# Constant matmuls on TensorE ahead of q, k, v and of two rounds of transpositions

## The chip, the cores and the metric

The kernel runs on the 8 cores of one Trainium2 chip as one program per core: four batch entries, and two cores for each of them, one for each half of its 1024 tokens. The cores do not talk to each other. The time is device microseconds of the slowest core, from one launch.

## The reference

The model is a "macaron" layer on x of shape (4, 1024, 256): half a local feed-forward module, a causal attention, and the local module again.

```python
def reference(...):
    x = L0_attn_x
    x = x + 0.5 * _L0_ffn_ref(_layernorm(x), wqkv, q_scale, k_scale, wo, ln_g, ln_b, w1, b1, w2, b2)
    x = x + _L0_attn_ref(_layernorm(x), Wq, Wk, Wv, Wo, q_norm_w, k_norm_w)
    x = x + 0.5 * _L0_ffn_ref(_layernorm(x), ...)
    return x
```

`_L0_ffn_ref` has two layers (DEPTH 2). Each one shifts half of its channels by one token, and then computes:

```python
    qkv = h @ wqkv                                    # 256 -> 3 * 512
    q = l2norm(q) * qs;  k = l2norm(k) * ksc          # 8 heads of 64
    q, k = rotary_xpos(q, k)
    o = local_attention(q, k, v)                      # window 128: own block and the one before
    x = x + o @ wo
    h = layernorm(shift_token(x)) * lg + lb
    a, g = jnp.split(h @ w1 + b1, 2, axis=-1)         # 2 * 682
    x = x + (a * gelu(g)) @ w2 + b2
```

## The kernel before

Tokens are cut into tiles of 128. A core works through three phases that overlap at their borders: `ffn1` (8 tiles, 2 layers), `attn`, `ffn2`. Within a phase the work of a tile is cut into stages. For the start of `ffn1`, where the change lies, they are: X and XN (layer norm of the input tile, on DVE and POOL), H (TensorE transposes the tile; ScalarE copies the rounded high part `ffn_hT_hi`, DVE the rest `ffn_hT_lo`), A1 (18 matmuls of 128x512 that give v, q and k; ScalarE copies v and squares q and k, DVE sums the squares and applies the rotation), AN (POOL raises the sums to the power -1/2 and scales q and k into `ffn_qk_tok`), A2 (8 transpositions of `ffn_qk_tok`; ScalarE and DVE split them into `ffn_qA`, `ffn_qB`, `ffn_kA`), S (four times two matmuls of rough scores into `ffn_s_ps`, of which DVE takes the maxima `ffn_top`), M (transposes the maxima), C and PV (exact scores, softmax, weighted v) and the rest of the layer. Between them stand the weight pieces: WD is a DMA into the staging room (its queue is SP), WS the split of a piece into a high part on ScalarE (`ffn_wqkv_hi`, `ffn_wo_hi`, `ffn_w_hi`, line 971) and a low part on DVE (line 1114).

The order is one list. Each stage of each tile has a time in a table (`SCHEDULES`), the list is sorted by it, and every engine runs its own share of the list strictly in that order. For tiles 0 to 2 TensorE's list is: H(0), A1(0), H(1), A2(0), A1(1), S(0,0), S(0,1), S(0,2), H(2), S(0,3), A2(1), M(0), A1(2), S(1,0), S(1,1), H(3) and so on. A waiting instruction holds up what is behind it on its engine alone.

The table has one more list, `extra`, which is empty in all three phases before the change. For an entry of it TensorE multiplies constants ahead of the stage that it names, into the PSUM bank that the stage itself will fill next (`fill` waits until that bank has been read):

```python
def keep_running(eng, c, bank, times):
    for _ in range(times):
        eng.matmul(bank[:, 0:2 * P], c["ident_bf"][:, :], c["band_bf"][:, :], start=True, stop=True)
...
                    if (stage, n, *part) in extra:
                        if stage in ("H", "M", "D1", "E2"):
                            bank = work.fill(eng, (stage, n))
                        elif stage == "A1":
                            bank = work.fill(eng, ("qkv", n, projections(n)[0]))
                        elif stage == "A2":
                            bank = work.fill(eng, ("qk", n, 0))
```

Of the kernel before, what the change touches and what calls it, by code (L numbers as in the profile page):

```python
# [248 lines left out]
def local_block(nc, phase, c, signals, chains, x_tile, x_rest, w, rope, layers, schedule, x_0=None, result=None,  # L249
# [140 lines left out]
    with ExitStack() as ctx:  # L390
# [995 lines left out]
        "once": [  # L1386
            ("TAIL", -0.314), ("SET", -0.522)],
        "extra": [
],
        "moved": [  # L1390
            (0.098, "F2", 6), (0.126, "A1", 1), (0.812, "X", 1), (0.600, "XN", 1), (-0.440, "RS", 0),
            (0.614, "RS", 3), (-0.083, "FB", 8), (-0.612, "XN", 13)],
# [965 lines left out]
```

How the kernel before makes its waits and increments, by code:

```python
    def wait(self, engine, name):  # L92
        if self.has(name):
            engine.wait_ge(self.semaphore, self.value(name))
# [19 lines left out]
    def fill(self, engine, use):  # L114
        bank, turns = self.number[use] % len(self.banks), self.number[use] // len(self.banks)
        if turns:
            engine.wait_ge(self.freed(use), self.free_base[bank] + turns)
        elif self.held:
            engine.wait_ge(*self.held[bank])
        return self.of(use)
# [31 lines left out]
    def wait(self):  # L153
        self.engine.wait_ge(self.semaphore, self.count)
# [48 lines left out]
    def build(self, pool):  # L203
# [8 lines left out]
        chain.step(pool.affine_select(out=self.c["band"][:, :], in_=self.c["band"][:, :], compare_op=ALU.is_ge,  # L212
                                      fill=MASKED, base=P, pattern=[[-1, 2 * P]], channel_multiplier=1))
        chain.wait()
        chain.step(pool.affine_select(out=self.c["band"][:, :], in_=self.c["band"][:, :], compare_op=ALU.is_ge,
                                      fill=MASKED, base=0, pattern=[[1, 2 * P]], channel_multiplier=-1))
        chain.wait()
        pool.tensor_copy(self.c["ident_bf"][:, :], self.c["ident"][:, :])
        pool.tensor_copy(self.c["ident_r"][:, :], self.c["ident"][0:16, 0:16])
        pool.tensor_copy(self.c["band_bf"][:, :], self.c["band"][:, :])
        pool.wait_ge(self.edge_in, 16 * 3)
        pool.tensor_copy(self.c["band_edge_T"][:, :], self.room).then_inc(self.done, 1)
        pool.wait_ge(self.done, 1)
# [1 line left out]
    def wait(self, engine):  # L226
        engine.wait_ge(self.done, 1)
```

## Time and profile before

| | |
|---|---|
| median of 3 runs | 1077.91 us (1075.1 to 1078.69) |
| the profiled execution | 1079.74 us; span of its slowest core (core 3) 1077.9 us |
| spans of the 8 cores | 1065.4 to 1077.9 us |
| busy, slowest core | TensorE 81%, VectorE (DVE) 61%, ScalarE (ACT) 51%, GpSimd (POOL) 40% of the span |
| mean granted TensorE clock, slowest core | 0.877 of full speed |

The trace has a start and a duration for every instruction. In a timeline row, the bracket gives how long the engine sat idle ahead of the instruction and what ended that idle time; a row without a bracket followed on without a wait.
### The profile page before, as it was taken

How to read it: one execution, taken by the hardware profiler on the slowest of the kernel's cores; microseconds unless marked ns; L12 is line 12 of the kernel's file. 1: busy time of each engine (PE TensorE's matmuls, PEld its weight loads, DVE VectorE, ACT ScalarE, POOL GpSimd, SP SyncE). 2: the span in 40 equal slices, each digit the busy share in tenths (PEclk: the TensorE clock that was granted, in tenths of full speed). 3: DMA queues.
4: the chain of work that ended last, by engine and by line, in shares of the span. 5: the costliest groups of instructions: out<-in, count | busy, mean ns of one | idle time of the engine just before them, and what ended most of it. 6: DMA issues, size and time to landing. Idle time of an engine off the chain costs nothing. (4 is left out here: it accounts for less than half of the span.)

```text
span 1077.9 us, 16837 instructions; the slowest of 8 cores (1065.4 to 1077.9 us)
## 1 busy us (share of the span) xinstructions
PE 869.9 (81%) x5841; PEld 734.6 (68%) x5841; DVE 654.1 (61%) x1847; ACT 544.5 (51%) x986; POOL 427.9 (40%) x620
## 2 busy tenths in 40 slices
PE   2668987988888988865777898996678888798996
PEld 2547876878777888765555555555567877678995
DVE  5777846665767553576877777006767446666242
ACT  3436555645655655333344666672546544465342
POOL 7575735445546422653211100007654134653121
PEclk9789988999999999977688999998789988777687
DMA  7110001000110003001000012100111110200000
GB/s 181 50 54 9 8 8 55 9 9 9 34 47 9 3 24 79 5 2 49 1 1 1 1 57 50 16 2 1 31 40 47 32 34 13 70 2 5 4 11 21
DMA packets 46980, 29.18 MB, mean 27 GB/s; under 512 B 29854, under 2 KB 42288, under 8 KB 46896
## 3 DMA queue, kind: packets, MB, share of 16 engines
q1 hardware_dynamic: 46896, 28.10, 9.8%
q8 instruction: 48, 0.79, 0.3%
q14 instruction: 36, 0.29, 0.1%
HBM read 25.73 MB, written 0.66 MB: 24 GB/s over the span
## 5 line engine op out<-in xcount | busy, mean ns | idle before, releaser
L1328 POOL TENSOR_TENSOR ffn_actT_lo<-ffn_act,ffn_actT_hi 128x256 fp32r<-128x256 f32 (+1 forms) x84 | 57.4, 692 | 145.5 <-ACT ffn_actT_hi L1060 145.2
L745 PE MATMUL ffn_work_ps<-ffn_hnT_hi,ffn_w_hi 128*128 128x256 f32 (+1 forms) x336 | 102.9, 306 | 14.1 <-DVE ffn_kA L1074 4.7
L1011 ACT ACTIVATE ffn_probs<-ffn_st_ps 128x512 f32<-128x512 f32 (+1 forms) x108 | 59.6, 558 | 85.5 <-PE ffn_st_ps L799 83.7
L747 PE MATMUL ffn_work_ps<-ffn_hnT_hi,ffn_w_lo 128*128 128x256 f32 (+1 forms) x336 | 100.9, 300 | 0.0
L2098 DVE CUSTOM_DVE_ANT_0 attn_s_ps<-attn_s_ps,attn_rough_mask 128x512 f32<-128x512 f32 (+3 forms) x160 | 91.4, 627 | 15.5 <-PE attn_s_ps L1751 15.3
L746 PE MATMUL ffn_work_ps<-ffn_hnT_lo,ffn_w_hi 128*128 128x256 f32 (+1 forms) x336 | 100.4, 299 | 0.0
L1296 POOL TENSOR_TENSOR ffn_inv<-ffn_inv,minus_half 128x8 f32<-128x8 f32 x53 | 88.9, 1678 | 4.4
L745 PE MATMUL ffn_work_ps<-ffn_wqkv_hi,ffn_hT_hi 128*128 128x512 f32 x160 | 77.3, 483 | 13.2 <-DVE ffn_kA L1074 7.1
L1734 PE MATMUL attn_st_ps<-attn_qT,attn_kT 128*128 128x256 f32 x288 | 78.3, 355 | 9.7 <-ACT attn_qT L1976 4.9
L774 PE MATMUL ffn_s_ps<-ffn_kA,ffn_qA 128*128 128x256 f32 (+1 forms) x208 | 50.3, 326 | 44.0 <-DVE ffn_top L1170 38.9
L1219 DVE SCALAR_TENSOR_TENSOR ffn_act<-ffn_work_ps,ffn_b,ffn_act 128x256 f32<-128x256 f32 (+1 forms) x84 | 38.6, 463 | 76.4 <-PE ffn_work_ps L747 46.6
L798 PE MATMUL ffn_st_ps<-ffn_qA,ffn_kA 128*128 128x256 f32 (+1 forms) x216 | 80.7, 375 | 0.0
L813 PE MATMUL ffn_o_ps<-ffn_v,ffn_probs 128*128 128x65 f32 x416 | 80.2, 283 | 0.0
L745 PEld LDWEIGHTS ffn_work_ps<-ffn_hnT_hi,ffn_w_hi 128*128 128x128 f32 x336 | 66.0, 196 | 17.9 <-issue 5.7
L1734 PEld LDWEIGHTS attn_st_ps<-attn_qT,attn_kT 128*128 128x128 f32 x288 | 53.9, 207 | 34.0 <-ACT attn_probs L1931 17.0
L1170 DVE CUSTOM_DVE_ANT_0 ffn_s_ps<-ffn_s_ps,band 128x256 f32<-128x256 f32 (+1 forms) x176 | 68.9, 432 | 12.0 <-PE ffn_s_ps L774 12.0
L1931 ACT ACTIVATE attn_probs<-attn_st_ps 128x512 f32<-128x512 f32 x96 | 55.2, 596 | 37.3 <-PE attn_st_ps L1743 24.6
L1751 PE MATMUL attn_s_ps<-attn_kT,attn_qT 128*128 128x512 f32 (+3 forms) x160 | 64.0, 454 | 12.4 <-DVE attn_top_of_block L2098 8.3
L811 PE MATMUL ffn_o_ps<-ffn_v,ffn_probs 128*128 128x65 f32 x368 | 72.3, 280 | 0.0
L746 PE MATMUL ffn_work_ps<-ffn_wqkv_lo,ffn_hT_hi 128*128 128x512 f32 x160 | 70.9, 443 | 0.0
L774 PEld LDWEIGHTS ffn_s_ps<-ffn_kA,ffn_qA 128*128 128x128 f32 x208 | 35.5, 211 | 51.7 <-issue 41.8
L1051 ACT ACTIVATE ffn_act<-ffn_work_ps,ffn_b 128x256 f32<-128x256 f32 (+1 forms) x84 | 38.1, 458 | 63.1 <-PE ffn_work_ps L747 41.1
(213 smaller groups left out, 2714.2 us busy)
## 6 DMA issues: line engine op xcount, KB each, us to landing
ffn_staged<-in_L_ffn_w SPq DMA_DIRECT2D x16, 341.0 KB, 3.4
ffn_staged<-in_L_ffn_wqkv SPq DMA_DIRECT2D x14, 384.0 KB, 4.8
ffn_rot<-in_rope_local SPq DMA_DIRECT2D x27, 128.0 KB, 3.6
ffn_staged<-in_L_ffn_wo SPq DMA_DIRECT2D x8, 256.0 KB, 3.8
ffn_x_shift<-x_tile SPq DMA_DIRECT2D x26, 63.5 KB
ffn_staged<-in_L_ffn_w SPq DMA_DIRECT2D x4, 384.0 KB, 4.7
x_tile<-in_L_attn_x SPq DMA_DIRECT2D x8, 128.0 KB, 7.1
ffn_staged<-in_L_ffn_w SPq DMA_DIRECT2D x4, 256.0 KB, 3.5
```

The lines of the kernel that those rows point to most:

```text
L745: eng.matmul(out, ahi, bhi, start=(k == 0), stop=False)
L746: eng.matmul(out, ahi, blo, start=False, stop=False)
L747: last = eng.matmul(out, alo, bhi, start=False, stop=(k == len(parts) - 1))
L774: last = eng.matmul(out, qA[:, h, i % RQ, :], keys, start=True, stop=True)
L798: eng.matmul(out3, kA[:, h, a, :], queries(qA, h), start=False, stop=False)
L811: eng.matmul(out[:, m, :], probs[:, (j - 1) % 2, h, P:2 * P], v1[:, of_v(j - 1), h, :], start=True, stop=False)
L813: last = eng.matmul(out[:, m, :], probs[:, j % 2, h, 0:P], v1[:, of_v(j), h, :], start=starts(j), stop=True)
L1170: last = eng.tensor_tensor_reduce(rough, rough, band[:, keys], 1.0, MASKED, ALU.add, ALU.max, top[:, n % 2, h:h + 1])
L1296: chain.step(eng.tensor_tensor(inv[:, n % 2, mine], inv[:, n % 2, mine], c["minus_half"][:, mine], ALU.pow))
L1734: last = eng.matmul(bank[:, m * PT:(m + 1) * PT], kT[:, h // 2, j * P:(j + 1) * P], qT[:, h // 2, h % 2, n % 2, :], start=True, stop=not m ...
L1751: eng.matmul(bank[:, 0:tiles * P], qT[:, h // 2, h % 2, n % 2, t * P:(t + 1) * P], kT[:, h // 2, b * SW * P:(b * SW + tiles) * P], start=T ...
L2098: last = eng.tensor_tensor_reduce(keys, keys, mask, 1.0, MASKED, ALU.add, ALU.max, to)
```

## The change

Three entries are added to `extra` of `ffn1`. TensorE multiplies the identity (bf16, 128x128) with the band mask (bf16, 128x256) 34 times ahead of A1(0), 24 times ahead of A2(0) and 12 times ahead of A2(1). Nobody reads the products; the stage's first real matmul into the bank overwrites them. Nothing else changes, and the lists of the other engines and of the DMA queues stay as they are.

```diff
         "extra": [
-],
+            (34, "A1", 0), (24, "A2", 0), (12, "A2", 1)],
```

TensorE's list at the first place, from H(0) (line 869) to q, k, v of tile 0 (lines 745 to 747); `ffn_work_ps` is the pool of four PSUM banks:

```order
 L869 MATMUL ffn_work_ps<-ident,band 128x128
 L869 MATMUL ffn_work_ps<-ident,x_tile 128x128 x2
+L45 MATMUL ffn_work_ps<-band_bf,ident_bf 128x256 x34
 L745 MATMUL ffn_work_ps<-ffn_wqkv_hi,ffn_hT_hi 128x512
 L746 MATMUL ffn_work_ps<-ffn_wqkv_lo,ffn_hT_hi 128x512
```

The 34 stand behind the three transpositions of H(0) and ahead of the first of the 18 matmuls.

TensorE's list at the second place, from the last of q, k, v of tile 0 to the transpositions of `ffn_qk_tok` of tile 0 (line 753):

```order
 L747 MATMUL ffn_work_ps<-ffn_wqkv_hi,ffn_hT_lo 128x512
 L869 MATMUL ffn_work_ps<-ident,x_tile 128x128 x3
+L45 MATMUL ffn_work_ps<-band_bf,ident_bf 128x256 x24
 L753 MATMUL ffn_work_ps<-ident,ffn_qk_tok 128x128 x8
 L745 MATMUL ffn_work_ps<-ffn_wqkv_hi,ffn_hT_hi 128x512
```

The 24 stand behind H(1), and q, k, v of tile 1 come after the eight transpositions as before.

TensorE's list at the third place, from H(2) and the last rough scores of tile 0 (line 774) to the transpositions of tile 1 and of the maxima of tile 0 (`ffn_top`):

```order
 L869 MATMUL ffn_work_ps<-ident,x_tile 128x128 x3
 L774 MATMUL ffn_s_ps<-ffn_kA,ffn_qA 128x128 x2
+L45 MATMUL ffn_work_ps<-band_bf,ident_bf 128x256 x12
 L753 MATMUL ffn_work_ps<-ident,ffn_qk_tok 128x128 x8
 L753 MATMUL ffn_work_ps<-ident,ffn_top 8x128
```

The 12 stand between S(0,3) and A2(1).

## Rows read from the trace of the kernel before

**Rows 1.** PE, core 3, 7 to 31 us: start, us, engine, line, xcount [idle before <-releaser].
```profile
7.69 0.64 PE L869 MATMUL ffn_work_ps<-ident,x_tile 128*128 128x128 f32 x2
14.25 0.77 PE L745 MATMUL ffn_work_ps<-ffn_wqkv_hi,ffn_hT_hi 128*128 128x512 f32 x1 [5.92 <-DVE ffn_hT_lo L1074]
...
19.26 0.40 PE L745 MATMUL ffn_work_ps<-ffn_wqkv_hi,ffn_hT_hi 128*128 128x512 f32 x1
19.50 0.40 PE L746 MATMUL ffn_work_ps<-ffn_wqkv_lo,ffn_hT_hi 128*128 128x512 f32 x1
...
20.66 0.49 PE L869 MATMUL ffn_work_ps<-ident,x_tile 128*128 128x128 f32 x3
29.34 1.94 PE L753 MATMUL ffn_work_ps<-ident,ffn_qk_tok 128*128 128x128 f32 x8 [8.19 <-POOL ffn_qk_tok L1306]
```

**Rows 2.** ACT and DVE, core 3, 17 to 31 us.
```profile
17.76 1.31 ACT L971 ACTIVATE ffn_wo_hi<-ffn_staged 128x512 fp32r<-128x512 f32 x2 [4.86 <-DMA ffn_staged<-in_L_ffn_wo]
...
20.85 0.60 ACT L994 ACTIVATE ffn_squares<-ffn_work_ps 128x512 f32<-128x512 f32 x1 [0.79 <-PE ffn_work_ps L747]
...
30.69 0.77 ACT L971 ACTIVATE ffn_w_hi<-ffn_staged 128x682 fp32r<-128x682 f32 x1 [6.61 <-DMA ffn_staged<-in_L_ffn_w]
...
18.42 1.37 DVE L1114 TENSOR_TENSOR ffn_wo_lo<-ffn_staged,ffn_wo_hi 128x512 fp32r<-128x512 f32 x2 [2.94 <-ACT ffn_wo_hi L971]
...
23.23 0.68 DVE L1134 TENSOR_REDUCE ffn_ss<-ffn_squares 128x8 f32<-128x512 f32 x1
```

**Rows 3.** POOL, PE, ACT and DVE, core 3, 42 to 60 us.
```profile
42.31 1.04 POOL L1306 TENSOR_TENSOR ffn_qk_tok<-ffn_room,ffn_inv 128x512 f32<-128x512 f32 x1
...
45.65 1.93 PE L753 MATMUL ffn_work_ps<-ident,ffn_qk_tok 128*128 128x128 f32 x8
...
46.77 0.59 ACT L956 ACTIVATE ffn_qA<-ffn_work_ps 64x512 fp32r<-64x512 f32 x1 [1.22 <-PE ffn_work_ps L753]
...
52.37 1.90 DVE L1114 TENSOR_TENSOR ffn_w_lo<-ffn_staged,ffn_w_hi 128x768 fp32r<-128x768 f32 x3 [1.14 <-ACT ffn_w_hi L971]
...
59.29 0.77 PE L774 MATMUL ffn_s_ps<-ffn_kA,ffn_qA 128*128 128x256 f32 x2 [6.12 <-DVE ffn_top L1170]
```

**Rows 4.** Stretches of core 3: us, busy us of each engine (instructions), granted clock, DMA.
```profile
25.90:29.30 3.40, 0.00 (x0) 0.00 (x0) 3.40 (x5) 0.00 (x0) 3.10 (x2) 0.50 0.40 23
39.50:49.50 10.00, 6.29 (x23) 5.32 (x24) 6.64 (x26) 3.05 (x6) 6.08 (x10) 0.50 0.00 0
49.80:56.30 6.50, 3.36 (x16) 2.46 (x14) 5.31 (x10) 4.74 (x9) 2.10 (x4) 1.00 0.29 92
```

**Rows 5.** PE, core 3, 1010 us: 128x256 bf16 at the half clock.
```profile
1009.95 0.44 PE L796 MATMUL ffn_st_ps<-band_bf,ident_bf 128*128 128x256 bf16 x1
...
1010.62 0.44 PE L796 MATMUL ffn_st_ps<-band_bf,ident_bf 128*128 128x256 bf16 x1
```

**Rows 6.** PE, core 3, tile 2: transpositions, first of q, k, v, first after them.
```profile
64.20 1.94 PE L753 MATMUL ffn_work_ps<-ident,ffn_qk_tok 128*128 128x128 f32 x8 [0.51 <-POOL ffn_qk_tok L1306]
...
66.01 0.78 PE L745 MATMUL ffn_work_ps<-ffn_wqkv_hi,ffn_hT_hi 128*128 128x512 f32 x1
...
71.34 0.28 PE L796 MATMUL ffn_st_ps<-band_bf,ident_bf 128*128 128x256 bf16 x1
```

**Rows 7.** PE, core 0: the same transpositions of tiles 1 and 2.
```profile
48.27 1.93 PE L753 MATMUL ffn_work_ps<-ident,ffn_qk_tok 128*128 128x128 f32 x8
...
66.81 1.94 PE L753 MATMUL ffn_work_ps<-ident,ffn_qk_tok 128*128 128x128 f32 x8 [0.50 <-POOL ffn_qk_tok L1306]
```

**Rows 8.** Spans and mean granted clock of the cores.
```profile
core 3: 1077.9 us, clock 0.877
core 4: 1074.7 us, clock 0.886
```

**Rows 9.** Stretches of a lowered granted clock: core 0, then core 3.
```profile
64.00:199.00 135.00, 118.98 (x705) 105.47 (x705) 88.26 (x242) 70.28 (x120) 73.25 (x99) 0.76 0.06 16
...
909.00:1068.00 159.00, 137.73 (x854) 128.25 (x854) 80.33 (x228) 72.85 (x140) 58.30 (x79) 0.74 0.06 17
```

## The prediction

> **What bounds the kernel now.** I read the page first: TensorE is busy for 81% of the span, so what counts is where it waits. The change lies in the first 50 us, and there the average says nothing; the timeline of that stretch does. On core 3, the slowest, TensorE ends H(0) at 8.3 us and does not start q, k, v of tile 0 before 14.25 us; it idles 8.2 us again until tile 0's transpositions at 29.34 us, whose releaser is POOL [rows 1]. The reader is to see in these two brackets that TensorE waits for others. It does not follow that it works at the wrong speed at the wrong moment, so the next question is who waits for TensorE.
>
> After q, k, v of tile 0 it is ScalarE alone, for 0.79 us ahead of the squares of k; its longer waits, 4.86 and 6.61 us, end on DMAs of weight pieces [rows 2]. DVE sums these squares only at 23.23 us, without a wait, 1.8 us after ScalarE has made them (20.85 + 0.60) [rows 2]: it is still busy with what began when the piece wo had come in at 17.76 us and its own wait of 2.94 us had ended [rows 2]. POOL, which releases A2(0), follows DVE. So DMA, DVE and POOL bound the first 30 us.
>
> At tile 1 it is different. `ffn_qk_tok` is complete at 43.35 us (42.31 + 1.04), TensorE reaches A2(1) at 45.65 us without a wait, and now ScalarE waits 1.22 us for these transpositions [rows 3]. From there the waits form a chain: ScalarE's copies of q and k, the maxima, the split w_hi; DVE's w_lo, which waits 1.14 us for w_hi; DVE's sums and maxima; and TensorE's S(1,1) at 59.29 us, which waits 6.12 us for DVE [rows 3]. Here TensorE is on the path at one point, A2(1).
>
> **The change part by part.** One added matmul is 128x256 in bf16. The same form stands in the scores: at half clock, three matmuls of 256 columns, the first of this very form, take 1010.62 - 1009.95 = 0.67 us, or 0.22 us each [rows 5]. At full clock 512 columns take 19.50 - 19.26 = 0.24 us, so 256 take 0.12 us [rows 1]. These are the two bounds of the price, 0.12 and 0.22 us.
>
> The 34 ahead of A1(0). They can start at 8.33 us (7.69 + 0.64), since their bank is unused. Wholly at half clock they end at 8.33 + 34 x 0.22 = 15.8 us, wholly at full clock at 12.4 us. The first use of TensorE before the change brought the clock up during q, k, v, so I expect a switch within the 34 and an end near 14 us: the real start stays at 14.25 us, or 1.6 us later at worst. What it gives: the 18 matmuls take 18 x 0.235 = 4.2 us in place of 20.66 - 14.25 = 6.4 us [rows 1]. That is 2.2 us for TensorE. ScalarE can take at most its 0.79 us of it, and DVE none, being 1.8 us behind. At worst q, k, v end at 15.8 + 4.2 = 20.0 us, still ahead of 20.66. Term: 0. The cover is DVE's backlog; without it the gain would be up to 0.79 us.
>
> The 24 ahead of A2(0). They start behind H(1) at 21.2 us and end, at half clock throughout, at 26.4 us; the transpositions cannot start before POOL at 29.34 us [rows 1]. Their bank was v's, which ScalarE has left by then. Three to five microseconds of idle time remain behind them; before the change the clock was at half again in the stretch 25.9 to 29.3 us, after TensorE had stopped at 21.2 us [rows 4], so I expect the transpositions to start at half clock in most cores. Even if not, ScalarE stands behind the piece of w1 that lands at 30.69 us and copies it until 31.46 us [rows 2], before it takes q. Term: 0.
>
> The 12 ahead of A2(1). No wait hides them: TensorE goes from S(0,3) to A2(1) directly. The granted clock is half from 39.5 to 49.5 us and full from 49.8 us [rows 4], so on core 3 all twelve run at half: 12 x 0.22 = 2.6 us. At full clock they would cost 12 x 0.12 = 1.4 us. I take 2.6, as the clock rose four microseconds after A2(1) began, when the twelve are over. What is late next: ScalarE's first copy of q moves from 46.8 to 49.4 us, and behind it on that engine the other copies, the maxima, w_hi, v and the squares of tile 2; then DVE, and S(1,1) at 61.9 us. Behind the twelve on TensorE stand also M(0) and q, k, v of tile 2. These get part of it back: half of them ran at half clock before, but ScalarE takes v only after w_hi, so nobody needs them sooner.
>
> Does a later stretch take up 2.6 us? A natural test is core 0, whose A2(1) starts at 48.27 us, 2.62 us behind core 3's; its A2(2) starts at 66.81, 2.61 behind [rows 3, 6, 7]. A delay of this size is carried. That is a delay of all engines, whereas the change delays TensorE first; a full absorption gives the lower bound 0.
>
> Sum: 0 + 0 + 2.6 = +2.6 us. On the profiled execution, 1079.74 us with 1.8 us around its span, that is 1082.3; it lies 1.8 us above the median of 1077.91, and the median plus 2.6 gives **1080.5 us**, +0.24%. No change that a measurement can tell is within 0.3%, 3.2 us, about the spread of the three runs.
>
> The rows show TensorE at half clock when it begins q, k, v after an idle stretch, and at full clock at the end of them [rows 1]. The Trainium skill, page "TensorE: Matmul & The Clock Gate", section Part 1, says that the throttled rate is the default and that activity releases it. By that rule the added matmuls pay wherever real matmuls follow at once; the trace agrees on the rate and not on the worth, since nobody waits for these 18. What it would make of the sum is the first rival.
>
> **The rivals.**
>
> *The gained clock reaches the end.* If others did wait for TensorE, q, k, v of tile 0 give 2.2 us, and tile 1's, from 29.34 us on, the like or less. Speaking for it: TensorE is the busiest engine. Against: ScalarE's only wait for it there is 0.79 us [rows 2]. With 2.2 + 1.5 us gained (1.5 being two thirds of it, an estimate), the time is 1074.2 us if the twelve cost nothing, 1076.8 us with them.
>
> *The twelve are hidden.* Some slack behind 59 us takes up the delay: 1077.9 us. For it: TensorE is not saturated (81%). Against: core 0.
>
> *The clock comes back later at tile 2* (the other side). S(1,1) moves by 2.6 us but q, k, v of tile 2 end only about 1.2 us later, so TensorE's idle time of 6.1 us before S(1,1) grows. In tile 2's turn q, k, v of the next tile took 71.34 - 66.01 = 5.3 us, partly at full clock [rows 6]; all at half they take 18 x 0.44 = 8.0 us. That adds at most 2.7 us: 1083.2 us, slower. It decides from 0.6 us on, which with 2.6 passes 3.2. Against it: the delay of both ends is similar, so the rise may as well come sooner.
>
> *The stretch of the lowered clock moves.* On core 0 the mean granted clock is 0.76 from 64 to 199 us; on core 3 it is 0.74 from 909 to 1068 us [rows 9]. Core 3 is the slowest, and core 4, which lacks that late stretch, ends 3.2 us before it [rows 8]. Dense matmuls on eight cores from 8 us on may bring the stretch forward on all cores: the median less 3.2 plus 2.6, so 1077.3 us. The same page of the Trainium skill, section Part 1, puts a rate of 13/16 down to several cores of a die running dense matmuls at once; a rate near that shows in this trace, though core 0 and core 3, of one die, have it in different stretches.
>
> **How the numbers follow.** Forecast 0.56 (of it 0.12 beyond +0.3%, since the runs spread by 3.6 us, and 0.01 below -0.3%); gained clock 0.12 (half of it below 1074.7); hidden 0.08; later clock 0.14 (0.12 of it slower); moved stretch 0.10 (0.03 faster). Faster 0.10, within 0.3% 0.66, slower 0.24. The range runs from 1075.8, inside the gained-clock case, to 1083.6, just above the later clock, and leaves out some 0.08 on either side.
>
> **What the changed profile would show.** Rows of line 45 at 8.3 us, 0.22 us apart, then 0.12, ended by 15.8; q, k, v of tile 0 0.23 apart from the first; ScalarE's wait ahead of the squares of k gone, and A2(0) still released by POOL at its old distance behind the DMA of wo. Between S(0,3) and A2(1) 2.6 us of line 45, ScalarE's wait for A2(1) up from 1.2 to 3.8 us, and the distance from POOL's last write of tile 1's `ffn_qk_tok` (43.35 us) to S(1,1) (59.29 us), 15.9 us now [rows 3], up to 18.5 us. The forecast is wrong if that distance does not grow, or if A2(0) comes earlier against POOL's work.

## The result and the profile after

The changed kernel took 1080.73 us in the median of 23 runs (1074.18 to 1139.61), the kernel before 1075.1 us in 23 runs of the same session: a ratio of 1.0055, 95% interval [1.0037, 1.0073], or 5.9 us slower. Forecast were 1080.5 us and a difference of 2.6 us. Measured twice more, on two chips, the same change gave 1.0005 [0.9986, 1.0024] and 1.0002 [0.9968, 1.0037]. Medians are over all runs, and ratios leave out those in which one die ran at a lower clock than the other. The profiled execution took 1080.19 us with a span of 1078.4 us.

The cores come first: span and mean granted clock.

```profile
core 0: 1078.4 us, clock 0.899
...
core 3: 1076.2 us, clock 0.884
core 4: 1060.8 us, clock 0.915
```

Core 0 is the slowest now, not core 3, and core 4 is 17.6 us ahead of it, where before it was 3.2 us ahead of the slowest [rows 8]. The eight cores run the same list, so their spread (17.6 us here) is larger than the 2.6 us that were forecast. To compare rows with those of before I stay on core 3.

TensorE on core 3 at tile 0, in the columns of [rows 1]:

```profile
7.63 0.64 PE L869 MATMUL ffn_work_ps<-ident,x_tile 128*128 128x128 f32 x2
8.06 5.13 PE L45 MATMUL ffn_work_ps<-band_bf,ident_bf 128*128 128x256 bf16 x34
14.98 0.47 PE L745 MATMUL ffn_work_ps<-ffn_wqkv_hi,ffn_hT_hi 128*128 128x512 f32 x1 [1.79 <-DVE ffn_hT_lo L1074]
15.29 0.40 PE L746 MATMUL ffn_work_ps<-ffn_wqkv_lo,ffn_hT_hi 128*128 128x512 f32 x1
15.53 0.40 PE L747 MATMUL ffn_work_ps<-ffn_wqkv_hi,ffn_hT_lo 128*128 128x512 f32 x1
...
18.96 0.39 PE L747 MATMUL ffn_work_ps<-ffn_wqkv_hi,ffn_hT_lo 128*128 128x512 f32 x1
21.50 0.62 PE L869 MATMUL ffn_work_ps<-ident,x_tile 128*128 128x128 f32 x3 [2.15 <-DVE x_tile L1108]
21.95 3.32 PE L45 MATMUL ffn_work_ps<-band_bf,ident_bf 128*128 128x256 bf16 x24
```
```profile
30.59 1.94 PE L753 MATMUL ffn_work_ps<-ident,ffn_qk_tok 128*128 128x128 f32 x8 [5.32 <-POOL ffn_qk_tok L1306]
```

ScalarE and DVE beside it:

```profile
19.00 1.32 ACT L971 ACTIVATE ffn_wo_hi<-ffn_staged 128x512 fp32r<-128x512 f32 x2 [6.19 <-DMA ffn_staged<-in_L_ffn_wo]
20.23 0.58 ACT L986 ACTIVATE ffn_v<-ffn_work_ps 128x512 f32<-128x512 f32 x1
20.71 1.08 ACT L994 ACTIVATE ffn_squares<-ffn_work_ps 128x512 f32<-128x512 f32 x2
...
32.53 0.77 ACT L971 ACTIVATE ffn_w_hi<-ffn_staged 128x682 fp32r<-128x682 f32 x1 [7.10 <-DMA ffn_staged<-in_L_ffn_w]
```

The 34 fill TensorE's wait and leave 1.79 us of it. q, k, v then run at 0.23 us each from the second one on, and take 4.2 us (from 14.98 to 0.23 behind the start of the last, 18.96) where they took 6.4. What follows is the lesson of this part: TensorE's next stage, H(1), which ran straight on before [rows 1], now waits 2.15 us for DVE. ScalarE's 0.79 us ahead of the squares of k is gone, and its waits for the pieces wo and w1 are longer than in [rows 2]. POOL still releases A2(0). On both sides it comes 11.6 us after ScalarE took up wo: 30.59 - 19.00 here, 29.34 - 17.76 before [rows 1, 2]. TensorE got 2 us faster and waits 2 us longer.

Tile 1 on core 3, in the columns of [rows 3]: POOL, TensorE, ScalarE and DVE.

```profile
44.16 1.04 POOL L1306 TENSOR_TENSOR ffn_qk_tok<-ffn_room,ffn_inv 128x512 f32<-128x512 f32 x1
```
```profile
44.14 0.66 PE L774 MATMUL ffn_s_ps<-ffn_kA,ffn_qA 128*128 128x128 f32 x2 [5.84 <-DVE ffn_top L1170]
...
47.50 2.78 PE L45 MATMUL ffn_work_ps<-band_bf,ident_bf 128*128 128x256 bf16 x12
```
```profile
50.07 1.81 PE L753 MATMUL ffn_work_ps<-ident,ffn_qk_tok 128*128 128x128 f32 x8
...
63.70 0.77 PE L774 MATMUL ffn_s_ps<-ffn_kA,ffn_qA 128*128 128x256 f32 x2 [5.88 <-DVE ffn_top L1170]
...
68.61 1.94 PE L753 MATMUL ffn_work_ps<-ident,ffn_qk_tok 128*128 128x128 f32 x8 [0.51 <-POOL ffn_qk_tok L1306]
...
70.42 0.78 PE L745 MATMUL ffn_work_ps<-ffn_wqkv_hi,ffn_hT_hi 128*128 128x512 f32 x1
...
75.94 0.31 PE L796 MATMUL ffn_st_ps<-band_bf,ident_bf 128*128 128x256 bf16 x1
```
```profile
51.17 0.59 ACT L956 ACTIVATE ffn_qA<-ffn_work_ps 64x512 fp32r<-64x512 f32 x1 [3.79 <-PE ffn_work_ps L753]
```
```profile
56.77 1.90 DVE L1114 TENSOR_TENSOR ffn_w_lo<-ffn_staged,ffn_w_hi 128x768 fp32r<-128x768 f32 x3 [1.14 <-ACT ffn_w_hi L971]
```

The twelve take 50.07 - 47.50 = 2.57 us, 0.214 each. ScalarE's wait for the transpositions goes from 1.22 to 3.79 us, and DVE's wait for w_hi stays at 1.14 us: DVE is simply later. From the end of POOL's write (45.20 us) to S(1,1) it is 18.5 us, against 15.9 us [rows 3]. TensorE's wait ahead of S(1,1) has not grown (5.88 us, 6.12 before), and q, k, v in tile 2's turn take 75.94 - 70.42 = 5.5 us (5.3 before) [rows 3, 6], although core 3 now has its lowered clock there.

The stretches of [rows 4] and [rows 9], core 3 and then core 0:

```profile
25.50:30.50 5.00, 0.00 (x0) 0.00 (x0) 4.96 (x9) 0.00 (x0) 4.68 (x4) 0.64 0.38 18
39.50:49.50 10.00, 4.45 (x19) 3.39 (x20) 7.07 (x28) 0.38 (x1) 6.40 (x8) 0.56 0.00 0
49.80:56.30 6.50, 6.25 (x26) 4.83 (x25) 2.75 (x4) 4.98 (x8) 2.37 (x5) 0.73 0.00 0
20.00:179.00 159.00, 129.26 (x742) 113.77 (x743) 108.78 (x292) 78.09 (x134) 90.80 (x120) 0.75 0.12 28
909.00:1068.00 159.00, 127.71 (x905) 115.43 (x904) 86.78 (x242) 79.86 (x154) 61.01 (x85) 0.92 0.06 17
```
```profile
64.00:199.00 135.00, 113.61 (x740) 99.26 (x741) 92.27 (x261) 71.72 (x124) 77.40 (x102) 0.88 0.06 16
```

The stretch of the lowered clock lies elsewhere: core 3 has it from 20 to 179 us instead of from 909 to 1068 us, and core 0 has it nowhere. For core 3 that is what the last rival described; that other cores would lose it, the rival did not say. And yet core 0, freed of it, is the slowest. Whether the change moved it is a question for the experiments.

A scale for the step that holds on all eight cores is the distance from S(0,1) to S(1,1): two starts of line 774, each behind a wait for DVE's maxima. On core 3 before, S(0,1) is this row, and S(1,1) stands in [rows 3]:

```profile
42.29 0.66 PE L774 MATMUL ffn_s_ps<-ffn_kA,ffn_qA 128*128 128x128 f32 x2 [6.06 <-DVE ffn_top L1170]
```

That is 17.00 us on core 3, and 16.98 to 17.00 on all eight, mean 16.99; after, it is 18.64 to 19.57, mean 19.31 (63.70 - 44.14 = 19.56 on core 3). The step is 2.3 us in the mean of the cores.

The distance to S(1,0) instead, the stage right behind q, k, v of tile 2, says when these end. It goes from 10.65 to 12.84 us in the mean, so they come 2.2 us later: next to nothing of the delay is made up on TensorE.

### The profile page after: what moved, and what is told of

It reads as the page before. It is cut to its first block and busy times, and to the rows that moved or that the text cites. A ratio compares the mean times of both kernels' runs of the same rounds, so it can differ in the third digit from the quotient of the medians.

```text
span 1078.4 us, 16977 instructions; the slowest of 8 cores (1060.8 to 1078.4 us)
## 1 busy us (share of the span) xinstructions
PE 867.4 (80%) x5911; PEld 728.0 (68%) x5911; DVE 658.3 (61%) x1847; ACT 544.4 (50%) x986; POOL 428.8 (40%) x620
## 5 line engine op out<-in xcount | busy, mean ns | idle before, releaser
L813 PE MATMUL ffn_o_ps<-ffn_v,ffn_probs 128*128 128x65 f32 x416 | 78.3, 277 | 0.0
L798 PE MATMUL ffn_st_ps<-ffn_qA,ffn_kA 128*128 128x256 f32 (+1 forms) x216 | 77.6, 361 | 0.0
L1751 PE MATMUL attn_s_ps<-attn_kT,attn_qT 128*128 128x512 f32 (+3 forms) x160 | 62.7, 437 | 13.2 <-DVE attn_top_of_block L2098 8.3
L811 PE MATMUL ffn_o_ps<-ffn_v,ffn_probs 128*128 128x65 f32 x368 | 71.0, 275 | 0.0
L1316 POOL CAST ffn_kB<-ffn_kA 64x512 fp32r<-64x512 f32 x54 | 32.8, 609 | 94.1 <-ACT ffn_kA L957 94.1
```

Of the source, the lines that this page charges most:

```text
L798: eng.matmul(out3, kA[:, h, a, :], queries(qA, h), start=False, stop=False)
L811: eng.matmul(out[:, m, :], probs[:, (j - 1) % 2, h, P:2 * P], v1[:, of_v(j - 1), h, :], start=True, stop=False)
L813: last = eng.matmul(out[:, m, :], probs[:, j % 2, h, 0:P], v1[:, of_v(j), h, :], start=starts(j), stop=True)
L1751: eng.matmul(bank[:, 0:tiles * P], qT[:, h // 2, h % 2, n % 2, t * P:(t + 1) * P], kT[:, h // 2, b * SW * P:(b * SW + tiles) * P], start=T ...
```

## The experiments

Theory: only the twelve cost; they put their own duration on the path ScalarE, DVE, and it is carried to the end. Rivals: one of the other two entries costs or gains as well, or the added matmuls change something later (the stretch of the lowered clock, tile 2), so that the total differs from the step. "Step" below is the mean of the eight cores' distance S(0,1) to S(1,1), less the 16.99 us of before. In the expectations, theory D is that the twelve are the whole cost, B that the other two entries or the added matmuls as such cost too, and S that what goes beyond the step is chance in which core is slowest.

**The parts alone.** Four kernels on one chip, each with one list in `extra`.

Only the twelve:

```diff
         "extra": [
-],
+            (12, "A2", 1)],
```

> Only the 12 ahead of A2(1) are kept. Theory D (the twelve are the whole cost): 4 to 7 us slower than before, as the full change (+5.9 us, ratio 1.0055); the step at A2(1) is 2.3 us in the trace and the rest comes later, from that step. Theory B (the 34 and the 24 cost too): about +2.5 us, the step alone, ratio 1.002. Theory S (the excess over 2.6 us is chance in which core is slowest): +2.5 us here as well, but then the 34 and 24 alone give 0.

Ratio 1.0023 [0.9995, 1.0052], or 2.5 us, as B and S have it and below the 4 to 7 of D; step +2.2 us. Core 3, TensorE:

```profile
20.15 0.40 PE L747 MATMUL ffn_work_ps<-ffn_wqkv_hi,ffn_hT_lo 128*128 128x512 f32 x1
```
```profile
45.34 2.48 PE L45 MATMUL ffn_work_ps<-band_bf,ident_bf 128*128 128x256 bf16 x12
47.65 1.04 PE L753 MATMUL ffn_work_ps<-ident,ffn_qk_tok 128*128 128x128 f32 x8
...
60.81 0.76 PE L774 MATMUL ffn_s_ps<-ffn_kA,ffn_qA 128*128 128x256 f32 x2 [6.11 <-DVE ffn_top L1170]
```

q, k, v of tile 0 are back at the half clock until the last few, and the step is there all the same. In this execution the clock rose within the twelve: they took 2.31 us instead of 2.57, and the eight transpositions behind them 1.04 instead of 1.9. So the twelve pay a part of their price back at once, on some cores.

Without the twelve:

```diff
         "extra": [
-],
+            (34, "A1", 0), (24, "A2", 0)],
```

> The 34 and the 24 are kept, the 12 left out. Theory D: no difference, within 1.5 us of before; A2(0) and A2(1) start where they did, measured from the arrival of the weight piece wo. Theory B: 3 us slower, ratio about 1.003, with the same starts of A2(0) and A2(1) and the loss later. Theory S: no difference. The rival of the prediction in which the gained clock reaches the end: 1 to 4 us faster.

Ratio 1.0026 [0.9983, 1.0069], step 0.0 us. Core 3:

```profile
20.57 2.78 PE L45 MATMUL ffn_work_ps<-band_bf,ident_bf 128*128 128x256 bf16 x24
29.28 1.94 PE L753 MATMUL ffn_work_ps<-ident,ffn_qk_tok 128*128 128x128 f32 x8 [5.93 <-POOL ffn_qk_tok L1306]
```
```profile
45.52 1.93 PE L753 MATMUL ffn_work_ps<-ident,ffn_qk_tok 128*128 128x128 f32 x8
...
59.16 0.77 PE L774 MATMUL ffn_s_ps<-ffn_kA,ffn_qA 128*128 128x256 f32 x2 [6.12 <-DVE ffn_top L1170]
```

A2(0) at 29.28 and S(1,1) at 59.16 us are where they were before (29.34 and 59.29) [rows 1, 3], and the distance is 16.98 to 17.01 us on all eight cores: 58 added matmuls, nothing gained and nothing lost up to there. The time, 2.8 us with an interval from -1.8 to 7.5, decides nothing, and it does not tell this kernel from the one with only the twelve.

Only the 34:

```diff
         "extra": [
-],
+            (34, "A1", 0)],
```

> Only the 34 ahead of A1(0). Theories D and S: no difference, within 1.5 us. Theory B: up to 3 us slower if the first set is what costs; if the 24 are, nothing here while the kernel without the 12 is slower. The q, k, v of tile 0 take 4.2 us in place of 6.4 us in any case, and the wait of ScalarE ahead of the squares of k goes from 0.8 us to 0.

Ratio 1.0041 [0.9994, 1.0088], step 0.0 us. The trace shows no step and the interval holds no change, but also 1.008: this chip's runs spread too much for a verdict by time.

The dose at tile 1 doubled:

```diff
         "extra": [
-],
+            (24, "A2", 1)],
```

> Only matmuls ahead of A2(1), but 24 in place of 12. The clock rises some 4 us after they begin, so the step at A2(1) is 16 to 18 x 0.22 + 6 to 8 x 0.12 = 4.4 to 4.8 us. Theory D with a loss that grows with the step: 8 to 11 us slower, ratio 1.008 to 1.010. If the cost is the step alone: 4.5 us slower, ratio 1.004. Theory B and S: the step alone.

Ratio 1.0082 [1.0046, 1.0119], 8.9 us; step +3.7 us. Core 3, TensorE and ScalarE:

```profile
48.67 5.05 PE L45 MATMUL ffn_work_ps<-band_bf,ident_bf 128*128 128x256 bf16 x24
53.56 1.04 PE L753 MATMUL ffn_work_ps<-ident,ffn_qk_tok 128*128 128x128 f32 x8
```
```profile
54.19 0.59 ACT L956 ACTIVATE ffn_qA<-ffn_work_ps 64x512 fp32r<-64x512 f32 x1 [5.63 <-PE ffn_work_ps L753]
```

Twice the matmuls make 1.6 times the step, since part of them and the transpositions behind them run at the full clock. The time, however, grew by more than twice the step. That is the excess of the first comparison again (5.9 against 2.3), and it led to the next four.

**The dose, and the twelve in another place.** On one other chip: the change itself, the twelve moved into a wait, four times the dose, and 40 in that wait. S(0,1) waits 6 us for DVE; H(2) comes two stages later, so its bank can take the products.

> The changed kernel itself, timed beside the others. If the cost is the step of 2.3 us at A2(1) and nothing else that repeats: 2 to 4 us slower, ratio 1.002 to 1.004. If the 5.9 us of the first measurement belong to the change: ratio 1.004 to 1.007.

The change: 1.0005 [0.9986, 1.0024], or +0.5 us; step +2.2 us. The 5.9 us did not come back, and the time also lies below the 2 to 4 us expected of the step alone, though the interval reaches 2.6.

The 34, the 24, and the twelve ahead of S(0,1); the first line is the bank of a filler ahead of a stage S:

```diff
-                            bank = sc.fill(eng, (n, part[0]))[:, 0, :]
+                            bank = work.fill(eng, ("H", n + 2))
...
-],
+            (34, "A1", 0), (24, "A2", 0), (12, "S", 0, 1)],
```

> The same 70 matmuls, but the twelve stand ahead of S(0,1), where TensorE waits 6 us for DVE, and write the bank that H(2) fills next. Theory D (what costs is that A2(1) comes later): no step in DVE's work between 44 and 60 us and no difference in time, within 1.5 us. Theory B (the added matmuls cost in themselves, by the clock or otherwise): 3 us or more slower, as the full change.

Ratio 0.9995 [0.9979, 1.0011], step 0.0 us. Core 3, TensorE and ScalarE:

```profile
38.85 1.48 PE L45 MATMUL ffn_work_ps<-band_bf,ident_bf 128*128 128x256 bf16 x12
45.09 0.59 PE L774 MATMUL ffn_s_ps<-ffn_kA,ffn_qA 128*128 128x128 f32 x2 [4.75 <-DVE ffn_top L1170]
...
48.38 1.93 PE L753 MATMUL ffn_work_ps<-ident,ffn_qk_tok 128*128 128x128 f32 x8
```
```profile
49.49 0.59 ACT L956 ACTIVATE ffn_qA<-ffn_work_ps 64x512 fp32r<-64x512 f32 x1 [1.22 <-PE ffn_work_ps L753]
```

ScalarE's wait is 1.22 us, the value of [rows 3]. The same twelve matmuls, 70 added in all, make no step where TensorE waits anyway. It is their place, not their number. That is read from the trace; the times of this kernel and of the change on this chip (0.9995 and 1.0005) have intervals that overlap.

The dose, four times:

```diff
         "extra": [
-],
+            (48, "A2", 1)],
```

> 48 matmuls ahead of A2(1) and no others. The step is about 17 x 0.21 + 31 x 0.11 = 7 us. If a step is carried to the end one for one: 7 us slower, ratio 1.0065. If it grows on the way, as 24 of them with their step of 3.7 us and 8.8 us in time suggest: 12 us or more slower, ratio above 1.010. If later slack takes some of it up: under 5 us.

Ratio 1.0084 [1.0066, 1.0102], 9.0 us; step +6.5 us. Core 3, TensorE:

```profile
49.73 6.41 PE L45 MATMUL ffn_work_ps<-band_bf,ident_bf 128*128 128x256 bf16 x48
55.98 1.04 PE L753 MATMUL ffn_work_ps<-ident,ffn_qk_tok 128*128 128x128 f32 x8
...
69.14 0.77 PE L774 MATMUL ffn_s_ps<-ffn_kA,ffn_qA 128*128 128x256 f32 x2 [6.11 <-DVE ffn_top L1170]
```

A delay at this point reaches the end: the interval, 7.1 to 11.0 us, excludes both zero and a delay that is taken up on the way. It also lies above the step of 6.5, though not by far.

40 in the wait:

```diff
-                            bank = sc.fill(eng, (n, part[0]))[:, 0, :]
+                            bank = work.fill(eng, ("H", n + 2))
...
-],
+            (40, "S", 0, 1)],
```

> 40 matmuls ahead of S(0,1) alone, 4.4 us of the 6 us that TensorE waits there at full clock. They should keep the clock up until A2(1), so that its transpositions take 0.11 us each in place of 0.21 and the rough scores a little less: DVE is 0.5 to 0.9 us earlier at 60 us than in the kernel before. Theory D: 0 to 1 us faster, not to be told from no difference. If the clock is at half when they start, they overrun the wait and cost up to 2.5 us.

Ratio 1.0004 [0.9983, 1.0024], step -0.7 us. Core 3:

```profile
38.18 4.54 PE L45 MATMUL ffn_work_ps<-band_bf,ident_bf 128*128 128x256 bf16 x40
44.40 0.41 PE L774 MATMUL ffn_s_ps<-ffn_kA,ffn_qA 128*128 128x128 f32 x2 [1.68 <-DVE ffn_top L1170]
```

They fill all but 1.68 us of the wait, and S(0,1) then starts fast (0.41 us for 0.66). The distance shrank on all eight cores, by 0.3 to 1.2 us, but the total did not follow: a gain of this size at one stage is not to be seen in the time.

**The change a third time**, on one more chip, beside the moved twelve.

> The change itself, measured once more beside the kernel before. Theory: the twelve matmuls ahead of A2(1) delay VectorE by 2.2 to 2.6 us at tile 1, and that is carried to the end; the 5.9 us of the first comparison was this step plus scatter of the slowest core. It expects a ratio of about 1.0022 (2.4 us), within 1.000 to 1.0045. Rival: a second loss of some 3 us that the step does not hold, 1.0055 as in the first comparison. The step at tile 1 in the trace is 2.2 to 2.4 us by either.

Ratio 1.0002 [0.9968, 1.0037], step +2.4 us.

> The 34 and the 24 as in the change, and the twelve put ahead of S(0,1), into a wait of TensorE, once more. Theory: no step at tile 1, ratio 1.000, within 0.9985 to 1.0015, and some 2.4 us faster than the change on the same chip. Rival, a second loss that comes with the added matmuls themselves and not with the step: about 1.003 (3 us).

Ratio 0.9986 [0.9944, 1.0027], step 0.0 us. The change agrees with the theory's range, and neither interval is narrow enough to separate 2.4 us from nothing; a second loss of 3 us that stays with the change is not supported by these two chips.

**All runs together.** The four comparisons with the twelve ahead of A2(1) (1.0055, 1.0005, 1.0002, 1.0023), each weighted by the inverse square of its interval's width, give 1.0027, or 2.9 us. The five without a step there (1.0026, 1.0041, 0.9995, 1.0004, 0.9986) give 1.0002. The difference, 2.7 us, is near the 2.3 us of the traces and the 2.6 us of the sum. But it rests on the first comparison: the other three alone give 1.0009, or 1.0 us. And 1.0055 and 1.0005, whose intervals do not even overlap, are the same kernel: what an interval of one session holds is not all that varies. So the time neither confirms nor refutes the 2.3 us.

The mean span of the eight cores, over the same runs as the ratios, scatters less than the slowest core. By it 24 matmuls ahead of A2(1) cost 8.2 us [7.0, 9.4] and 48 cost 9.7 [8.7, 10.6], both more than their steps of 3.7 and 6.5. The change is 1.3 us [0.2, 2.4] longer than the kernel with the moved twelve on the second chip and 0.0 [-2.2, 2.2] on the third. So with the larger doses something is added behind the step, and what it is stays open; for the twelve no such addition is seen there.

**Is the step carried?** I compared when the same DVE instructions start, in the mean of eight cores, against four executions without such a step (without the twelve, only the 34, the first of the moved twelve, 40 in the wait; among themselves they spread by 1.8 us at 830 us and 2.1 at the end). Hardly any core shows a stretch of the lowered clock in any of these. The column at 44 us lies ahead of the twelve.

| us late at | 44 us | 60 us | 301 us | 541 us | 830 us | the end |
|---|---|---|---|---|---|---|
| the change, second time | 0.7 | 3.1 | 3.1 | 3.1 | 2.8 | 1.8 |
| the change, third time | 0.9 | 3.5 | 2.4 | 0.9 | 0.5 | -0.8 |
| 24 ahead of A2(1) | -0.1 | 3.9 | 4.2 | 3.6 | 3.8 | 6.5 |
| 48 ahead of A2(1) | 0.9 | 7.5 | 7.4 | 7.9 | 7.8 | 9.1 |

The column at 60 us holds the step and what stood at 44 us, which differs from execution to execution. Up to 301 us each row keeps what it had, within 1.1 us. Beyond, one execution of the change drifts to nothing, and the last 250 us add or take 1 to 3 us. So the step is carried up to 301 us in all four rows and up to 830 us in three; on the end of any one execution lies a scatter as large as the step of the twelve.

## Why the prediction was right or wrong

**The 34 and the 24: term 0, right.** The 34 ended by 13.2 us on core 3, within the two bounds, and neither TensorE's gain of 2 us nor the added work reached anyone: DVE's x_tile and POOL's `ffn_qk_tok` set the starts. DVE's backlog was named as the cover, and the kernel without the twelve shows it: A2(0) at its old place. The clock was at half again when A2(0) began, as expected (0.50 from 28.5 us on): the mean of 0.64 is that of a stretch that begins right behind the 24, and the eight transpositions took 1.94 us as before.

That the throttled rate is the default and activity releases it, as the Trainium skill says in "TensorE: Matmul & The Clock Gate", Part 1, agrees with the rows on the rate: the twelve 0.214 us apart in the change, and 0.11 in the kernel with 40 in the wait (4.54 us). It was worth nothing at tile 0, for nobody waits for what it speeds up: H(1) turns 2 us of gain into 2.15 us of wait.

**The twelve: term +2.6 us, right in mechanism and nearly in size.** 12 x 0.214 = 2.57 us on core 3, ScalarE's wait up by 2.57, and 15.9 to 18.5 us for the distance, as the prediction put it. In the mean of eight cores it is 2.3 us, since on some of them the clock rises within the twelve and A2(1)'s own transpositions then go faster (1.04 us for 1.93, in the kernel with only the twelve).

One step missed here. The prediction had part of the delay coming back to q, k, v of tile 2, which would end only 1.2 us later. They ended 2.2 us later in the mean, and what came back went to A2(1), which is on the path. Where q, k, v of tile 2 do start at the full clock, they wait instead. This row is core 3 in the second profile of the change; no such wait stands there before:

```profile
52.55 0.50 PE L745 MATMUL ffn_work_ps<-ffn_wqkv_hi,ffn_hT_hi 128*128 128x512 f32 x1 [0.77 <-DVE ffn_kA L1074]
```

The wait is for DVE's split of A2(1)'s transpositions, which are in the same pool of four banks. The sum does not change by it, since nobody needs these q, k, v sooner.

**What missed: the size of the whole in that session.** The sum was laid on a median of three runs, 1077.91 us; 23 runs of the same kernel gave 1075.1. That the 1080.5 us came out close to 1080.73 is luck: the base was 2.8 us lower than the one used, and the difference 3.3 us larger than the one forecast. +5.9 us lies outside the 0.3% on which the prediction put most of its chance. The interval [4.0, 7.8] us excludes the 2.6 of the sum. The two repetitions, 0.5 [-1.5, 2.6] and 0.2 [-3.5, 4.0] us, both hold 2.3. The step cannot be what differs, since the trace has it at 2.2 to 2.4 us each time. What made that session's difference larger I cannot say; the scatter of the slowest of eight cores is a candidate and not shown as its cause.

**The rivals.** The gained clock reaches the end: fell, since A2(0) waits for POOL unmoved. The twelve are hidden: fell for the stage itself by the traces (a step on every core, 2.4 and 3.1 us late still at 301 us) and, for larger delays, by the dose (8.9 us for 24, 9.0 for 48). That the 2.3 us of the twelve reach the end is not shown: the repeated times hold zero, and one of two executions has lost them by 541 us. The clock comes back later at tile 2: fell, 5.5 us for those q, k, v against 5.3 on core 3, 5.6 against 5.7 in the mean of the cores, and the wait ahead of S(1,1) no longer than before. The stretch of the lowered clock moves: it did lie elsewhere, but it does so from execution to execution. The change's own second and third profiles have none at all. Of the kernel before there is one profile, so how often it has the stretch is not known.

## What to carry to other kernels

Before filling an engine's idle time to keep its clock up, ask who waits for that engine next: a faster TensorE ahead of DVE's or POOL's work only waits longer. Filler belongs into a wait that a trace shows, with room to spare at the slow price (12 x 0.214 us in a wait of 6); the same filler where the engine runs straight on, and another waits for it, costs up to its full duration at that stage. And when the expected effect is 0.2%, read the step in the trace on all cores: here it repeated to 0.3 us (2.2 to 2.4 us in four executions), while the time of the same kernel against the one before came out at 0.55%, 0.05% and 0.02%.

## What the runs showed of the hardware

**A lowered clock of about 160 us.** In the profile of before every core has one stretch of about 160 us in which the granted clock is 0.81 wherever it is not at half: cores 2 and 3 from 909 to 1069, the others from 39 to 199 us. After, only cores 2 and 3 have it, from 20 to 179. In the moved twelve's first profile no core has one, and its spans lie within 1064.8 and 1070.6 us; in its second, cores 0 and 1 have it from 18 to 181 us, and cores 2 and 3 a short one near 1050. It comes in pairs of cores. On core 3 after, matmuls of 512 columns start 0.26 us apart in the stretch (52.11 and 52.37 us), and 0.23 ahead of it. The Trainium skill ("TensorE: Matmul & The Clock Gate", Part 1) describes a rate of 13/16 that takes a whole die while several of its cores run dense matmuls; the rate agrees, but here it took two cores of a die, ended after 160 us while the matmuls went on, and some executions lack it.

**The time at half clock sorts the cores.** In the third profile of the change cores 0, 2, 4 and 6 spent 174 to 184 us at half clock (mean granted clock 0.913 to 0.918) and span 1058.1 to 1063.4 us; cores 1, 3, 5 and 7 spent 200 to 219 us there (0.898 to 0.906) and span 1068.1 to 1076.2. The list is the same on all eight, and none has the lowered stretch. Whether more half clock makes a core late or a late core waits more and so loses its clock, the rows do not say. The slowest of eight is the reported time, so this spread goes straight into it.
